# Weighted sum of a graph layer: VectorE adds two steps behind one wait, and its loop moves in the program

### Which function is being tuned?

```python
row, col = (edge_index[0], edge_index[1])
e = alpha_src[row] + alpha_dst[col]
m = jax.ops.segment_max(e, col, num_segments=n)
e_exp = jnp.exp(e - m[col])
s = jax.ops.segment_sum(e_exp, col, num_segments=n)
att = e_exp / (s[col] + 1e-16)
out = jax.ops.segment_sum(att[:, :, None] * x_proj[row], col, num_segments=n)
```

### What does the change do?

The separate `add` of one step becomes `add_two`, called at every odd step from the third on: it waits for the later of two products and then adds both, the second add still waiting for the first. Each add stands as often as before. The one memset of `XN` becomes 25 memsets of two tiles each, which puts 24 more instructions ahead of the loop.

```diff
-                dve.memset(cut(g.XN, 0, [1, T * AW]), 0.0).then_inc(s_z, 1)
+                for t in range(0, T, 2):
+                    last = dve.memset(cut(g.XN, t * AW, [1, 2 * AW]), 0.0)
+                last.then_inc(s_z, 1)
...
-                def add(i, j, packs):
-                    k = i * U + j
-                    at = window(packs, j)
-                    dve.wait_ge(s_pa, fin(k))
-                    dve.wait_ge(s_acc, fin(k - 1))
-                    dve.tensor_tensor(out=cut(g.XN, at * AW, [1, AW]), in0=pa[:, j % 4, 0:AW],
-                                      in1=cut(g.XN, at * AW, [1, AW]), op=ALU.add).then_inc(s_acc, 1)
+                def add_two(i, j0, packs):
+                    dve.wait_ge(s_pa, fin(i * U + j0 + 1))
+                    for j in (j0, j0 + 1):
+                        at = window(packs, j)
+                        dve.wait_ge(s_acc, fin(i * U + j - 1))
+                        dve.tensor_tensor(out=cut(g.XN, at * AW, [1, AW]), in0=pa[:, j % 4, 0:AW],
+                                          in1=cut(g.XN, at * AW, [1, AW]), op=ALU.add).then_inc(s_acc, 1)
...
-                        if j >= 2:
-                            add(i, j - 2, packs)
+                        if j >= 3 and j % 2:
+                            add_two(i, j - 3, packs)
...
-                    for j in (U - 2, U - 1):
-                        add(i, j, packs)
+                    add_two(i, U - 2, packs)
```

### Where does the old version spend its time?

How to read it: one execution, slowest core, us unless ns; L and a number is a source line. 1 busy time by engine, 2 the same in 40 slices (tenths; PEclk the granted TensorE clock), 3 DMA queues, 4 the chain that set the end, 5 groups by cost and what they waited for, 6 DMA issues and landing times. The chain is left out here.

```text
span 5431.1 us, 86827 instructions
## 1 busy us (share of the span) xinstructions
PE 3664.3 (67%) x14954; PEld 2292.5 (42%) x14955; DVE 3365.2 (62%) x8775; ACT 1713.2 (32%) x5347; POOL 2865.8 (53%) x2394
## 2 busy tenths in 40 slices
PE   0677667677899999550865995666766764049990
PEld 0333322222677777440643563333433434026660
DVE  4555567676999999651445556777777776024443
ACT  1233344343233223110002434555555551001110
POOL 1655488688788888113013326777777731510006
PEclk9888788788999999855558996777677775579995
DMA  8465577677677677705223104444444420431114
GB/s 281 90 109 103 103 120 118 97 117 99 107 107 104 102 102 99 212 30 173 89 86 129 41 18 111 118 120 117 115 115 116 116 61 2 178 134 63 62 57 143
DMA packets 425013, 578.86 MB, mean 107 GB/s; under 512 B 65828, under 2 KB 361083, under 8 KB 422260
## 3 DMA queue, kind: packets, MB, share of 16 engines
q0 software_dynamic: 184000, 280.60, 30.2%
q1 hardware_dynamic: 211176, 245.10, 14.9%
q10 hardware_dynamic: 29664, 51.54, 2.5%
HBM read 321.80 MB, written 256.05 MB: 106 GB/s over the span
## 5 line engine op out<-in xcount | busy, mean ns | idle before, releaser
L355 POOL DMA_INDIRECT agg<-rows,idx x880 | 1524.2, 1732 | 494.9 <-ACT rows L333 266.7
L2625 POOL DMA_INDIRECT ring<-projected,ix x880 | 866.0, 984 | 349.1 <-issue 235.6
L2910 PE MATMUL pa<-weighted,one_hot 128*128 128x264 f32 x1760 | 755.3, 556 | 337.7 <-DVE weighted L2751 326.4
L368 PE MATMUL pr<-XN,mt 128*128 x1760 | 670.1, 470 | 21.2 <-ACT rows L333 0.4
L2910 PEld LDWEIGHTS pa<-weighted,one_hot 128*128 128x128 f32 x1760 | 389.1, 256 | 603.6 <-issue 319.2
L1964 POOL DMA_INDIRECT y_in<-expert_out,expert_row x150 | 143.7, 958 | 857.6 <-PEq L1957 809.1
L339 ACT ACTIVATE mt<-pm 128x128 f32<-128x128 f32 x880 | 242.0, 275 | 754.6 <-PE pm L377 743.3
L2751 DVE TENSOR_TENSOR weighted<-ring,step_weight 128x264 f32<-128x264 f32 x880 | 365.5, 420 | 134.4 <-issue 126.2
L333 ACT ACTIVATE rows<-pr 128x260 f32<-128x260 f32 x880 | 341.0, 387 | 306.4 <-PE pr L368 280.2
L2840 ACT ACTIVATE one_hot<-distance,ones 128x128 f32<-128x128 f32 x880 | 353.4, 402 | 249.2 <-PE pa L2910 228.8
L2760 DVE TENSOR_TENSOR XN<-pa,XN 128x264 f32 x880 | 376.5, 428 | 83.1 <-PE pa L2910 58.0
(11 more groups left out here) (379 smaller groups left out, 6249.2 us busy)
## 6 DMA issues: line engine op xcount, KB each, us to landing
src_rows<-srows SPq DMA_DIRECT2D x110, 512.0 KB
agg<-WS ACTq DMA_DIRECT2D x16, 1625.0 KB, 27.3
agg_in<-agg SPq DMA_DIRECT2D x40, 650.0 KB, 7.1
xi<-expert_in SPq DMA_DIRECT2D x190, 128.0 KB, 2.1
expert_out<-yo ACTq DMA_DIRECT2D x190, 128.0 KB, 1.7
expert_in<-zeros SPq DMA_DIRECT2D x47, 512.0 KB, 5.2
agg<-rows,idx POOLq DMA_INDIRECT x880
ring<-projected,ix POOLq DMA_INDIRECT x880
```

The source lines that it names most:

```text
L355: pool.indirect_dma_start(out=self.g.agg[a][:, :], out_offset=bass.IndirectOffsetOnAxis(ap=self.IDX[:, h, j:j + 1], axis=0), in_=self.R[:, ...
L368: pe.matmul(self.pr[:, j % 2, 0:GW], self.MT[:, j % 4, :], cut(self.g.XN, at * GW, [1, GW]), start=True, stop=True).then_inc(self.s_r, 1)
L2625: pool.indirect_dma_start(out=RG[:, b, j, :], out_offset=None, in_=flat(g.xp, 0, [XW, NP], [1, XW]), in_offset=bass.IndirectOffsetOnAxis(a ...
L2910: pe.matmul(pa[:, j % 4, 0:AW], OH[:, j % 4, :], PR[:, j % 4, :], start=True, stop=True).then_inc(s_pa, 1)
```

### How fast was the old version?

| what | us |
|---|---|
| time, median of 3 runs (5437.18 to 5441.92) | 5439.04 |
| the profiled execution's own time / its span | 5432.89 / 5431.1 |
| weigh, VectorE, 880 of 128x264 | 365.5 busy, 420 ns each |
| add, VectorE, 880 of 128x264 | 376.5 busy, 428 ns each |
| gathers, GpSimd, 880 | 866.0 busy, 984 ns each |
| products, TensorE, 1760 (two passes a step) | 755.3 busy, 556 ns each |
| first to last product of this stage | 3300.5 to 4463.7 |

### Did it help?

The edit cost 1.8% of the run time.

The changed kernel takes 5534.01 us (5533.17 to 5534.44, 4 runs) against 5438.11 us: slower by 1.8% (ratio 1.018, 95% interval 1.0166 to 1.0193), 95.9 us. The stage alone accounts for it: first to last product took 4463.7 - 3300.5 = 1163.2 us before, 4566.1 - 3307.5 = 1258.6 us after, 95.4 us more.

What follows compares the result with a forecast made beforehand. VectorE's turn was taken to set the pace, with GpSimd's gathers close behind. With 33 us lost over 55 turns and the jump unchanged, 5439 + 33 = 5472 us; predicted 5470 us, range 5400 to 5512.

Steps and rivals of the forecast that it cites:

- What bounds the stage: Second layer's weighted sum: VectorE's turn sets the pace; GpSimd has some 4% to give, so a gain stops near 45 us.
- The price of two chained adds: Second add of a pair waits for the first: starts 0.47 us apart against 0.36 us unchained, 0.11 us a pair.
- The wait for two products: End of a turn: the last pair waits for both products, leaving two adds instead of one, up to 0.45 us.
- The sum of a turn: Losses in one turn of the weighted sum: at most 1.3 us, 0.6 us taken, 33 us in 55 turns.
- the five pairs counted: Pairs ahead of the step that releases the end of a turn: 0.11 us each, 0.5 us together.
- The add moved behind the wait for the scores: Third step of a turn: the add that filled the wait for the scores moves behind it, up to 0.35 us.
- The jump back of the loop: Three-turn loop: the jump costs 4.79 us against 1.31 us between turns, 17 times, 59 us; likeliest it stays.
- likeliest case: The loop's jump back keeps its cost despite the new place: 5439 + 33 = 5472 us.
- the other side of the prediction: New place removes most of the jump's 3.5 us: 59 off, 33 on, about 5413 us; chance of faster 0.35.

### Why was the prediction wrong?

Where only the place of that arithmetic in the changed kernel was altered (both addresses computed ahead of the pair's waits, same adds, same waits), the time fell from 5534.0 to 5426.6 us, 107 us, and then GpSimd's gathers set the pace (ScalarE waited 79.1 us in 1000 for gathered rows, 6.6 us before the change). Pairs without the memset split cost 148 us (5590.7 against 5442.5 us), so most of their cost is this. The remaining 41 us are not fully divided: the gathers cap what the arithmetic could give back, and by an estimate some 20 us go with a lower granted clock of TensorE (of the turns without the jump, those at a like clock took 2.3 to 2.5 us more with the pairs, all together 2.8 us). With one wait for two products but a weighting between most of the adds, and the same short jump, the kernel took 5413.3 us, so pairs with both addresses computed early are within 13 us of adds that stand apart, as far as the gathers let it show.

**What bounds the stage: right.** VectorE was said to set the pace with GpSimd close behind. After the change GpSimd waits 95.0 us in 1000 for VectorE, 40.2 before. Pairs were said to lose time, and they do.

**The price of two chained adds: the step that failed.** It was worked out as 0.47 us from start to start, 0.11 us a pair more than before, from two chained operations of the kernel before that start 0.39 us apart. Those have fixed addresses. The adds have an address that is computed, and in the trace they start 0.61 to 0.70 us apart, with gaps of 0.27 and 0.20 us that alternate with the number of register operations (five or four). The trace of the kernel before already had this price: the last two adds of a turn followed each other directly there, with 0.28 us of idle time between them (the add at 4007.12 us). With both addresses computed earlier the adds start 0.46 us apart: the term was right for an add without arithmetic and 0.14 to 0.23 us a pair too small for these. The mechanism that was missed: where the wait sits on the register arithmetic, the arithmetic starts only when the wait is over, and the engine is idle until it is done. The Trainium skill, page "Advanced Engine Details and Errata", section "Sequencer Loop", has the sequencer push engine instructions into a queue, where they wait for their semaphores, and start control instructions itself. The trace agrees: with the wait on the add itself, and the arithmetic ahead, the gap is 0.03 to 0.04 us, and with the wait on the arithmetic 0.20 to 0.27 us.

**The wait for two products: mis-sized in the same way.** The prediction counted up to 0.45 us at the end of a turn, for one more add after the last product. The first add's arithmetic also stands behind the wait for the later product. Computing only the first add's address earlier saved 63 us (5470.6 us), only the second's 67 us (5466.95 us).

**The sum of a turn.** At most 1.3 us, likely 0.6 us, was predicted, as other waits were to absorb a part; pairs alone cost 148 us in 55 turns, 2.7 us a turn. With the some 0.65 us that the traces show between the starts of two paired adds, the five pairs counted would come to 1.5 us a turn in place of 0.5. From the kernel before to the changed one the idle time ahead of the adds rose from 83.1 to 187.9 us, 1.9 us a turn. The add moved behind the wait for the scores was put at up to 0.35 us; VectorE's wait for the scores grew from 43.5 to 68.5 us in all, 0.45 us a turn, part of the 2.7 us.

**The jump back of the loop: wrong in its likeliest case.** It was said to stay at 4.8 us. It fell to 1.8 us, close to the 1.3 to 1.7 us of the gaps between turns inside the loop, and gave back 57 us (5590.7 with the pairs at the loop's old place, 5534.0 with the split memset): the size that the other side of the prediction had named. But it does not follow from the place alone. With only the memset split the jump stayed at 5.0 to 5.8 us and the kernel took 5450.6 us; with only the pairs, which make the body 24 instructions shorter, it stayed at 4.3 to 5.1 us. Late start and short body together made it short, and the instruction queue carried 64 packets instead of 149. The Trainium skill, page "Runtime: NRT & Kernel Launch", section "Instruction fetch mechanics", says that a taken branch to a place outside the fetched window forces a fetch before execution goes on. The trace agrees: 5 packets fewer for each of the 17 jumps, and 3.3 us less each by the times (57 / 17), 3.0 us by the gaps (4.8 us on average with the pairs alone, 1.8 us after the change).

**The range.** 5400 to 5512 us did not hold 5534 us, although the jump gave back what had been left out of the likeliest case: with the jump left long, as forecast, it would have been 5590.7 us, 120 us over the forecast. That the miss is only 64 us is luck: the jump's gain hid a part of the error on the pairs.

### What carries over to other kernels?

Before two operations of an engine are put next to each other behind one wait, look at what its sequencer does between them: computed addresses that were free between two waits already over become bare time behind a wait that is not. Compute them ahead of the wait, so that the wait sits on the operation itself. A jump back that shows several microseconds of "issue" became short here through the loop's start and length together, so read the gap at the jump in the trace after any edit that adds or removes instructions.

### What did the runs show of the hardware that was not expected?

Four or five register operations on VectorE's sequencer, held back by a wait, leave the engine idle for 0.20 or 0.27 us between two adds, 0.07 us more with the fifth, against 0.03 us where they are done ahead of the wait. A jump back cost 4.3 to 5.8 us or 1.8 us for loops of 324 to 372 instructions, and 24 instructions of start or of length decided which. An expected gain of some 43 us from moving the loop alone came to nothing, as the jump stayed long (5450.6 against 5442.5 us).
